# Attention with adaptive layer norm and experts on eight cores: scores and maxima of groups two to six per head, in TensorE's row halves

## The chip, the cores and the metric

One Trainium2 chip, one program on all 8 of its cores, each with 256 of the 2048 tokens as its own queries and all 2048 tokens as keys. The metric is the device time in microseconds of the slowest core.

## What is computed

The reference, cut to what matters here (float32 throughout; 2048 tokens of width 128, 16 heads of 64 dimensions, 8 experts of width 256, two of them taken per token):

```python
h = layernorm(x) * (1 + ca) + sa
q, k, v = split(h @ W_qkv)                       # 16 heads x 64
weights = softmax(q @ k.T / 8)                   # per head, over 2048 keys
x = x + ga * ((weights @ v) @ W_out)
h = layernorm(x) * (1 + cb) + sb
x = x + gb * sum over the two best experts of share * (silu(h @ W1) * (h @ W2)) @ W3
```

## The kernel before, in words

The kernel never forms keys or values. It turns the normalised tokens once (`zt`, 128 x 2048), folds the query and key weights of each head into one 128 x 128 matrix (`qk`, from `bk_pairs` and `wq_t`), and takes queries in the space of the tokens (`q`), so that a score is a product over 128 rows of `zt` and `q`. The values' weights are likewise folded with the output's (`w_vo`), and the probabilities are multiplied with the tokens themselves (`zv`). Row 0 of a turned token is 1, and row 0 of a query holds minus the query's maximum over all keys, so the maximum is subtracted by the same product.

For precision every operand of the large products is split into a high and a low part in a float32 format that TensorE takes in one pass (F32R), and each product is made of three: low x high, high x high, high x low.

The work goes in 8 groups of two heads (512 columns: 2 heads x 256 queries) of 8 steps each, so 64 steps; a step takes two tiles of 128 keys. For a step `s`:

- TensorE makes the scores in `scores` (L1382 to L1410): six products of 512 columns for the two tiles, between which it puts the maxima.
- ScalarE takes the exponential of both tiles at once (L767, 128 x 1024) and copies it to its high part (L772).
- VectorE subtracts the high part to get the low part (`low_part`, L365 to L371). GpSimd does this for steps 1 to 5 alone (`POOL_LOW`).
- Two steps later (`LAG`) TensorE makes the values: `values_high` (four products, L1438 and L1439) and `values_low` (two, L1448). Groups 0 and 7 use twice as many products of 256 columns.

Score banks are two pairs (`scores` of step s waits for the exponential of s - 2), `probs` has two slots and `p_high`/`p_low` three.

Ahead of the steps that need them run the **maxima**: a group has 16 units, each one matmul of 128 queries x 512 keys (`maximum`, L1277), alternating between two PSUM banks (`AUX`, `AUX + 1`), each reduced by VectorE (L926). `UNITS_BY_STEP` says how many units a step takes: 2 from step 8 on. When a group's units are all reduced, VectorE takes the maximum over blocks (L931), TensorE turns the result (L1289, "turn"), VectorE negates it (L947) and SyncE copies it by DMA into row 0 of the group's queries (L422).

**Later fills** are single pieces of work that a step may hold, at its end, by the table `LATER` (step: what): queries of a group (`q`, six products of 256 columns, `split_queries` L1182 to L1192), weights (`bk`, `m`, `bv`, `vo`), and, at steps `OUT_AT` = 3 and 6 of a group, the output of the group before (`out`, L1350), which VectorE divides and adds to `y` (L956, L965). All use one PSUM bank per group (`later_bank`), so a fill waits until the one before has been taken out of it (`later_fill`, L1305 to L1356).

The order on every engine is written out by hand, and each engine runs its own list strictly in order. Three places matter beside the steps:

- SyncE's list (L400 to L432): loads, then for each group the row of maxima; behind the row of group 4 it waits for the last query fill (q7, step 24) and issues the DMAs of the experts' weights `w1`, `w2`, `w3` (3 MB), which take the place of the early weights in SBUF.
- GpSimd's list: after the low parts it prepares weights; `pool.wait_ge(ffn_in, 48)` (L540) waits for the three weight DMAs; then come 8 multiplications (L545) and 24 casts and subtractions (L554, L558), and only then `second_root(0)` (L603 to L606), the root of the second norm, on which VectorE's `last_norm(0)` and TensorE's `turn_rows(0)` (L1488) depend.
- TensorE's end: `values_high(62)`, `turn_rows(0)`, `values_low(62)`, `values_high(63)`, `logits(0)`, and so on, in this order.

Of the kernel before, what the change touches and what calls it, by code (L numbers as in the profile page):

```python
# [27 lines left out]
P = 128  # L28
BANK = 512
# [18 lines left out]
UNITS_BY_STEP = [4, 2, 5, 3, 5, 5] + [3] * 2 + [2] * (STEPS - 8)  # L48
OUT_AT, LAST_OUT_AT = (3, 6), (3, 5)
SPLIT_FROM = 2  # L50
# [8 lines left out]
POOL_LOW = range(1, 6)  # L59
# [22 lines left out]
               "low0": 2, "low1": 3, "m1": 2, "low2": 3, "q1": 6, "low3": 7}  # L82
START_TAKES = ("mods", "bk_first", "own", "m_first", "z0", "q0", "bk0", "z1", "z2", "z3", "low0", "m0", "low1", "m1", "low2", "q1",
# [9 lines left out]
LATER = {2: "q2", 3: "bk1", 4: "m2", 5: "bv0", 6: "bv1", 9: "vo0", 12: "q3", 13: "m3", 15: "q4", 16: "vo1", 17: "vo2",  # L93
         20: "q5", 21: "q6", 23: "vo3", 24: "q7"}


def build_program():
# [8 lines left out]
    WQ_T = dram_in("wq_t_dram", [P, GROUPS, P])  # L106
# [15 lines left out]
    with ctx:  # L122
        x = sb("x", [P, KT, P])
        zv_high, zv_low = sb("zv_high", [P, KT, P], F32R), sb("zv_low", [P, KT, P], F32R)
        scoring = ExitStack()
        with scoring:
            zt_high, zt_low = (sb(n, [P, TOKENS], F32R, where=scoring) for n in ("zt_high", "zt_low"))
            q_high, q_low = (sb(n, [P, GROUPS * BANK], F32R, where=scoring) for n in ("q_high", "q_low"))

        up = sb("up", [P, QT, E * HID])  # L130
        up_high, up_low = sb("up_high", [P, E * HH, OWN], F32R), sb("up_low", [P, E * HH, OWN], F32R)
# [6 lines left out]
        silu_c, c_wide = sb("silu_c", [P, 2]), sb("c_wide", [P, P])  # L138
        mods = sb("mods", [P, 4])
# [9 lines left out]
        xn2 = sb("xn2", [P, QT, P])  # L149
        h_t = sb("h_t", [P, OWN])  # L150
        h_high, h_low = sb("h_high", [P, OWN], F32R), sb("h_low", [P, OWN], F32R)
        silu_g = sb("silu_g", [P, 2, BANK])
        out_t = sb("out_t", [P, OWN])
# [6 lines left out]
        with early:  # L160
            z_aug = sb("z_aug", [P, KT, P], where=early)
            wq_t = sb("wq_t", [P, GROUPS, P], where=early)
            wk, wv = (sb(n, [P, HEADS * DH], where=early) for n in ("wk", "wv"))

            bk_pairs, wout_pairs = (sb(n, [P, GROUPS, 2 * P], where=early) for n in ("bk_pairs", "wout_pairs"))
            bv_t = sb("bv_t", [P, GROUPS, P], where=early)
            qk = sb("qk", [P, GROUPS, 2 * P], where=early)
            cmat_k, cmat_v = sb("cmat_k", [P, P], where=early), sb("cmat_v", [P, P], where=early)
            qk_high, qk_low = (sb(n, [P, GROUPS - SPLIT_FROM, 2 * P], F32R, where=early) for n in ("qk_high", "qk_low"))
# [32 lines left out]
        own_split, qk_split = sem("own_split"), sem("qk_split")  # L202
# [55 lines left out]

        def step_aux(s):
            work = [("max", u) for u in range(units_by(s - 1), units_by(s))]  # L260
# [4 lines left out]

        aux = [("max", u) for u in range(START_UNITS + EARLY_UNITS)] + [("turn", 0)]
        for s in range(STEPS):
            aux += [work for work in step_aux(s) if work not in aux]
        aux_no = {work: n for n, work in enumerate(aux)}
        ring = [work for work in aux if work != ("turn", 0)]  # L270

        def unit_at(u):

            g, n = divmod(u, UNITS_G)
            h, n = divmod(n, UNITS_H)
            return g, QT * h + n % QT, n // QT
# [11 lines left out]
        def step_queries(q, s):  # L288

            g, t = divmod(s, STEPS_G)  # L290
            half = t // (STEPS_G // 2)
            if g == 0:
                return q[:, HALF * half:HALF * (half + 1)]
            if g == GROUPS - 1:
                return q[:, BANK * g:BANK * (g + 1)].rearrange("p (h t n) -> p t h n", h=2, n=P)[:, half]
            return q[:, BANK * g:BANK * (g + 1)]
# [4 lines left out]

        def aux_bank(work):
# [3 lines left out]
            n = ring.index(work)  # L306
            return psum[:, AUX + n % 2 if n >= START_UNITS else START_AUX[n % len(START_AUX)], :]

        def fill_before(work):

            if work == ("turn", 0):
# [1303 lines left out]
```

## Time and profile before

| | us |
|---|---|
| median of 3 runs | 277.85 (277.80 to 277.92) |
| the profiled execution, its own time | 277.72 |
| its span, first to last instruction, slowest core (core 4) | 276.1 |
| spans of the eight cores | 274.9 to 276.1 |
| busy in the span: TensorE / VectorE / ScalarE / GpSimd | 269.9 / 204.8 / 175.7 / 96.9 |
| mean granted TensorE clock, every core | 1.00 |

Engines in the rows: PE is TensorE's matmuls, PEld its weight loads, DVE VectorE, ACT ScalarE, POOL GpSimd, SP SyncE. L1404 is line 1404 of the kernel before. Matmuls are pipelined: the record of one goes on after the next has started, so what one costs in a row of them is the distance between two starts (or two ends), not its duration. A matmul in plain float32 leaves two records.

### The profile page before, as it was taken

The numbers are of one execution on the slowest core, as the hardware profiler recorded it, in microseconds if no ns is written. First come the engines' busy times: TensorE is split into PE (matmuls) and PEld (weight loads), VectorE is DVE, ScalarE is ACT, GpSimd is POOL, SyncE is SP. The second block draws the span as 40 slices with busy tenths as digits, with TensorE's granted clock in tenths as the row PEclk, the third lists the DMA queues.
The fourth block names the chain that finished last, engine by engine and source line by source line (L and its number), as shares of the span: only waits on it lengthen the run. The fifth ranks groups of instructions, "written<-read, shape, count | busy, mean of one in ns | idle before, by whom it ended". The sixth has DMA issues, their size and how long they took to land.

```text
span 276.1 us, 5289 instructions; the slowest of 8 cores (274.9 to 276.1 us)
## 1 busy us (share of the span) xinstructions
PE 269.9 (98%) x1503; PEld 233.0 (84%) x1503; DVE 204.8 (74%) x352; ACT 175.7 (64%) x221; POOL 96.9 (35%) x151
## 2 busy tenths in 40 slices
PE   7989999999999999999999999999999999999996
PEld 7768999998878888888888888888888889998886
DVE  4966967586868688868888899899978645475781
ACT  2595956467656766567656765666666777665761
POOL 6757395960020000000000699999600000024510
PEclk9999999999999999999999999999999999999999
DMA  6930000000000000000029100000000000000000
GB/s 148 291 80 0 2 0 2 1 0 2 0 0 4 0 0 4 0 0 2 0 108 311 42 0 0 2 0 1 4 0 0 1 2 0 2 0 4 0 1 21
DMA packets 3875, 7.17 MB, mean 26 GB/s; under 512 B 620, under 2 KB 2440, under 8 KB 3464
## 3 DMA queue, kind: packets, MB, share of 16 engines
q1 hardware_dynamic: 3560, 6.70, 8.6%
q8 instruction: 14, 0.23, 0.4%
q10 hardware_dynamic: 288, 0.13, 0.2%
q14 instruction: 13, 0.11, 0.1%
HBM read 6.69 MB, written 0.13 MB: 25 GB/s over the span
## 4 chain that ended last, share of the span: by engine, by line
PE 96%; ACT 1%; issue 1%; POOL 1%; ACTq 0%; POOLq 0%
PE psum L1407 11%; PE psum L1448 11%; PE psum L1404 11%; PE psum L1408 11%; PE psum L1438 11%; PE psum L1439 11%; PE psum L1277 10%; PE psum L1350 3%; PE psum L1146 3%; PE psum L1516 1%; PE psum L1519 1%; PE psum L1517 1%; PE psum L1535 1%; PE psum L1338 1%; PE psum L1173 1%; PE psum L1167 1%
## 5 line engine op out<-in xcount | busy, mean ns | idle before, releaser
L926 DVE TENSOR_REDUCE max_parts<-psum 128x1 f32<-128x512 f32 x128 | 87.0, 689 | 33.5 <-PE psum L1277 31.0
L767 ACT ACTIVATE probs<-psum 128x1024 f32<-128x1024 f32 x63 | 64.7, 1027 | 61.8 <-PE psum L1408 59.1
L370 DVE TENSOR_TENSOR p_low<-probs,p_high 128x1024 fp32r<-128x1024 f32 x58 | 74.7, 1287 | 10.3 <-ACT p_high L772 9.2
L772 ACT CAST p_high<-probs 128x1024 fp32r<-128x1024 f32 x63 | 66.2, 1051 | 8.8
L1404 PE MATMUL psum<-q_low,zt_high 128*128 128x512 f32 (+1 forms) x160 | 58.1, 363 | 0.0
L1407 PE MATMUL psum<-q_high,zt_high 128*128 128x512 f32 (+1 forms) x160 | 55.7, 348 | 0.0
L1408 PE MATMUL psum<-q_high,zt_low 128*128 128x512 f32 (+1 forms) x160 | 55.6, 348 | 0.0
L1438 PE MATMUL psum<-p_high,zv_high 128*128 128x512 f32 (+1 forms) x160 | 53.5, 347 | 0.0
L1439 PE MATMUL psum<-p_high,zv_low 128*128 128x512 f32 (+1 forms) x160 | 53.4, 347 | 0.0
L1277 PE MATMUL psum<-zt_high,q_high 128*128 128x512 f32 x128 | 51.3, 403 | 0.1
L1448 PE MATMUL psum<-p_low,zv_high 128*128 128x512 f32 (+1 forms) x160 | 40.5, 351 | 0.0
L1439 PEld LDWEIGHTS psum<-p_high,zv_low 128*128 128x128 f32 x160 | 30.2, 189 | 4.1
L1407 PEld LDWEIGHTS psum<-q_high,zt_high 128*128 128x128 f32 x160 | 30.2, 189 | 3.9 <-issue 0.2
L1408 PEld LDWEIGHTS psum<-q_high,zt_low 128*128 128x128 f32 x160 | 30.2, 189 | 3.9
L1438 PEld LDWEIGHTS psum<-p_high,zv_high 128*128 128x128 f32 x160 | 30.2, 189 | 3.9
L1404 PEld LDWEIGHTS psum<-q_low,zt_high 128*128 128x128 f32 x160 | 30.3, 189 | 3.3
L545 POOL TENSOR_TENSOR w<-w,gate_rows 128x256 f32<-128x256 f32 x8 | 7.7, 990 | 70.9 <-DMA w<-w_dram 70.9
L1448 PEld LDWEIGHTS psum<-p_low,zv_high 128*128 128x128 f32 x160 | 26.9, 189 | 4.3
L1277 PEld LDWEIGHTS psum<-zt_high,q_high 128*128 128x128 f32 x128 | 24.0, 188 | 4.8 <-issue 0.8
L558 POOL TENSOR_TENSOR w_low<-w,w_high 128x256 fp32r<-128x256 f32 x24 | 20.6, 862 | 0.0
L606 POOL TENSOR_TENSOR rstd<-newton,minus_half 128x1 f32<-128x1 f32 x2 | 2.1, 1060 | 48.8 <-DVE newton L1016 48.8
L554 POOL CAST w_high<-w 128x256 fp32r<-128x256 f32 x24 | 17.4, 729 | 0.1
(163 smaller groups left out, 311.7 us busy)
## 6 DMA issues: line engine op xcount, KB each, us to landing
w<-w_dram SPq DMA_DIRECT2D x3, 1024.0 KB, 10.3
x<-x_dram SPq DMA_DIRECT2D x4, 256.0 KB, 4.9
wv<-wv_dram SPq DMA_DIRECT2D x1, 512.0 KB, 9.0
wout_pairs<-wout_dram SPq DMA_DIRECT2D x2, 256.0 KB, 9.5
wmod<-wmod_dram SPq DMA_DIRECT2D x1, 256.0 KB, 6.6
wk<-wk_dram SPq DMA_DIRECT2D x1, 256.0 KB, 6.8
wq_t<-wq_t_dram SPq DMA_DIRECT2D x1, 256.0 KB, 7.5
wk<-wk_dram SPq DMA_DIRECT2D x1, 192.0 KB, 6.3
```

The costliest lines, as they stand in the source:

```text
L370: engine.tensor_tensor(p_low[:, s % SLOTS, :], probs[:, s % 2, :], p_high[:, s % SLOTS, :].bitcast(F32), ALU.subtract).then_inc(low_ok[by], 1)
L558: pool.tensor_tensor(low, w, high.bitcast(F32), ALU.subtract).then_inc(w_split, 1)
L767: act.activation(probs[:, s % 2, :], psum[:, SCORE + 2 * (s % 2):SCORE + 2 * (s % 2) + 2, :] .rearrange("p a n -> p (a n)"), ACT.Exp, scal ...
L772: act.copy(p_high[:, s % SLOTS, :], probs[:, s % 2, :]).then_inc(high_ok, 1)
L926: dve.tensor_reduce(max_parts[:, g % 2, n:n + 1], aux_bank(work), AX_X, ALU.max).then_inc(aux_taken, 1)
L1277: pe.matmul(aux_bank(work), q_high[:, col:col + P], zt_high[:, BANK * c:BANK * (c + 1)], start=True, stop=True).then_inc(aux_filled, 1)
L1404: pe.matmul(bank, zt_high[:, keys], step_queries(q_low, s), start=True, stop=False)
L1407: pe.matmul(bank, zt_high[:, keys], step_queries(q_high, s), start=False, stop=False)
L1408: ins = pe.matmul(bank, zt_low[:, keys], step_queries(q_high, s), start=False, stop=True)
L1438: pe.matmul(sums(s), zv_high[:, tile, :], high, start=(first_of_sums(s) and i == 0), stop=False)
L1439: pe.matmul(sums(s), zv_low[:, tile, :], high, start=False, stop=False)
L1448: ins = pe.matmul(sums(s), zv_high[:, tile, :], low, start=False, stop=(last_of_sums(s) and i == len(parts(s)) - 1))
```

## The change

For groups 2 to 6 (`HEAD_GROUPS`, 40 of 64 steps) the queries stay in the 64 dimensions of their head, and keys are now formed: `kb` (key weights scaled by the norm's modulation, `kb_high`, `kb_low`), and `k` = `kb` x `zt`, for each group four fills of 512 keys, of three products each, with both heads' keys one above the other in 128 rows. ScalarE takes the high part of each fill, VectorE the low part. Scores and maxima are then products over 64 rows: head 0 in rows 0 to 63, head 1 in rows 64 to 127, into different banks. A score is made of four products of 256 columns for each head (the fourth adds minus the maximum), a maximum unit pair of one product of 512 columns for each head, and VectorE reduces both banks with one instruction.

In these groups TensorE takes two steps at a time (`two_steps`): the first pairs of maxima, the scores of both steps, the second pairs, then for each step values, turns and later fills. `OUT_AT` becomes (4, 6). GpSimd also makes the low part of every fourth step from 17 to 45. Groups 0, 1 and 7 keep their form; the maxima of group 2 and part of group 3 fall into steps 5 to 15 as pairs. The folded weights of groups 2 to 6 (`m`, `bk`) are no longer made. The DMAs of the experts' weights move behind the row of group 6 and the last `vo` fill.

```diff
-UNITS_BY_STEP = [4, 2, 5, 3, 5, 5] + [3] * 2 + [2] * (STEPS - 8)
-OUT_AT, LAST_OUT_AT = (3, 6), (3, 5)
+UNITS_BY_STEP = [4, 2, 5, 3, 5, 7] + [2] * (STEPS - 6)
+OUT_AT, LAST_OUT_AT = (4, 6), (3, 5)
+HEAD_GROUPS = range(2, GROUPS - 1)
...
-START_TAKES = ("mods", "bk_first", "own", "m_first", "z0", "q0", "bk0", "z1", "z2", "z3", "low0", "m0", "low1", "m1", "low2", "q1",
+START_TAKES = ("mods", "bk_first", "own", "m_first", "z0", "q0", "bk0", "z1", "z2", "z3", "low0", "m0", "low1", "low2", "q1",
...
-LATER = {2: "q2", 3: "bk1", 4: "m2", 5: "bv0", 6: "bv1", 9: "vo0", 12: "q3", 13: "m3", 15: "q4", 16: "vo1", 17: "vo2",
-         20: "q5", 21: "q6", 23: "vo3", 24: "q7"}
+LATER = {1: ("kb", 0), 2: ("qq", 2), 4: ("bv", 0), 6: ("qq", 4), 8: ("vo", 0), 16: ("bv", 1), 24: ("vo", 1), 32: ("kb", 1),
+         40: ("vo", 2), 43: ("q", GROUPS - 1), 45: ("vo", 3)}
+LATER.update({STEPS_G * g - 13 + 2 * c: ("k", g, c) for g in HEAD_GROUPS for c in range(KEY_CHUNKS)})
+POOL_LOW = [*GATE_LOW, *range(STEPS_G * HEAD_GROUPS[0] + 1, STEPS_G * HEAD_GROUPS[-1] - 2, 4)]
...
             for g in range(1, GROUPS):
                 sp.wait_ge(neg_ok, g + 2)
...
+                if g in HEAD_GROUPS:
+                    sp.wait_ge(rows_zeroed, 1)
+                    for h, rows in enumerate(HEAD_ROWS):
+                        sp.dma_start(q_high[rows.start:rows.start + 1, BANK * g + OWN:BANK * (g + 1)].bitcast(F32),
+                                     neg_max[QT * h:QT * (h + 1), g % 2, :].bitcast(F32)).then_inc(row_in, 16)
...
-                if g == 4:
-                    sp.wait_ge(later_filled, later.index(("q", GROUPS - 1)) + 1)
+                if g == HEAD_GROUPS[-1]:
+                    sp.wait_ge(later_filled, later.index(("vo", GROUPS // 2 - 1)) + 1)
                     sp.dma_start(w1[:, :], W1).then_inc(ffn_in, 16)
...
+            for s in POOL_LOW[len(GATE_LOW):]:
+                low_part(pool, "pool", s)
             pool.wait_ge(ffn_in, 48)
...
+            def two_maxima(u):
...
+                dve.wait_ge(aux_filled, aux_no[work] + 1)
+                parts_of_heads = max_parts[:, g % 2, :].rearrange("p (h n) -> p h n", h=2)
+                dve.tensor_reduce(parts_of_heads[:, :, KEY_CHUNKS * b + c], psum[:, AUX:AUX + 2, :], AX_X, ALU.max).then_inc(aux_taken, 1)
...
+            def two_steps(s):
+                first, second, rest = two_steps_aux(s)
+                for work in first:
+                    take_aux(work)
+                if s - 1 not in POOL_LOW:
+                    low_part(dve, "dve", s - 1)
+                if by_heads(s - 1):
+                    for w in step_fills(s - 1):
+                        take_later(w)
+                for work in second:
+                    take_aux(work)
+                low_part(dve, "dve", s)
+                for work in rest[0:2]:
+                    take_aux(work)
+                for w in step_fills(s):
+                    take_later(w)
+                for work in rest[2:]:
+                    take_aux(work)
...
+            def head_keys(bank, g, c):
+                at, keys = slice(P * (g - HEAD_GROUPS[0]), P * (g - HEAD_GROUPS[0] + 1)), slice(BANK * c, BANK * (c + 1))
+                return three_products(bank, [a[:, at] for a in (kb_high, kb_low)], (zt_high[:, keys], zt_low[:, keys]))
...
+            def head_scores(s):
...
+                for i in range(2):
+                    keys = slice(P * (2 * t + i), P * (2 * t + i + 1))
+                    for n, (w, q) in enumerate(((k_low[:, g % 2, keys], q_high[:, at:at + OWN]), (k_high[:, g % 2, keys], q_low[:, low_cols(g)]),
+                                                (k_high[:, g % 2, keys], q_high[:, at:at + OWN]), (ones_r, q_high[:, at + OWN:at + BANK]))):
+                        if i == t == 0 and n == 3:
+                            pe.wait_ge(row_in, rows_landed(g))
+                        for h, rows in enumerate(HEAD_ROWS):
+                            ins = pe.matmul(psum[:, SCORE + 2 * (s % 2) + h, OWN * i:OWN * (i + 1)], w[rows, :], q[rows, :],
+                                            start=(n == 0), stop=(n == 3))
+                ins.then_inc(scored, 1)
...
+            def two_steps(s):
+                first, second, rest = two_steps_aux(s)
+                for work in first:
+                    aux_fill(work)
+                head_scores(s)
+                head_scores(s + 1)
+                for work in second:
+                    aux_fill(work)
+                for n in range(2):
+                    values_high(s + n - LAG)
+                    for work in rest[2 * n:2 * n + 1]:
+                        aux_fill(work)
+                    values_low(s + n - LAG)
+                    for work in rest[2 * n + 1:2 * n + 2]:
+                        aux_fill(work)
+                    for work in step_fills(s + n):
+                        later_fill(work)
```

ScalarE in these groups takes the fills of both steps after the exponential and copy of the second (`take_fills`). GpSimd splits the query weights of five groups (`split_query_weights`, 640 columns) and sets a stretch of the queries to zero ahead of its first low part, where it split 512 columns of `qk` before.

## Rows read from the trace of the kernel before

**Rows 1.** Stretches: us, busy of each engine (instructions), clock, DMA share, GB/s.
```profile
25.40:87.60 62.20, 62.03 (x390) 55.43 (x389) 46.84 (x71) 39.60 (x46) 26.52 (x18) 1.00 0.01 1
87.60:191.70 104.10, 104.10 (x484) 86.40 (x483) 86.17 (x122) 67.79 (x72) 37.65 (x49) 1.00 0.10 31
191.70:249.00 57.30, 57.30 (x348) 51.20 (x347) 38.65 (x59) 39.40 (x42) 7.58 (x9) 1.00 0.00 1
```

**Rows 2.** TensorE in order of time, group 3: start, us, line, operands, shape.
```profile
132.42 0.39 PE L1407 MATMUL psum<-q_high,zt_high 128*128 128x512 f32 x1
132.65 0.39 PE L1408 MATMUL psum<-q_high,zt_low 128*128 128x512 f32 x1
```

**Rows 3.** TensorE in order of time, group 7, products of 256 columns.
```profile
236.15 0.28 PE L1408 MATMUL psum<-q_high,zt_low 128*128 128x256 f32 x1
236.26 0.28 PE L1404 MATMUL psum<-q_low,zt_high 128*128 128x256 f32 x1
```

**Rows 4.** The chain that ended last: start, us, what.
```profile
43.26 0.86 PE psum L1173 x4
```

**Rows 5.** SyncE's event ahead of the three weight DMAs (first and last start).
```profile
L426 SPq EVENT_SEMAPHORE  x1: 17/17/17, 140.2 to 140.2; - x1
```

**Rows 6.** GpSimd in order of time: start, us, line, operation, what ended the idle time.
```profile
153.92 7.65 POOL L545 TENSOR_TENSOR w<-w,gate_rows 128x256 f32<-128x256 f32 x8 [70.88 <-DMA w<-w_dram]
...
196.31 1.44 POOL L558 TENSOR_TENSOR w_low<-w,w_high 128x256 fp32r<-128x256 f32 x2
246.51 1.54 POOL L606 TENSOR_TENSOR rstd<-newton,minus_half 128x1 f32<-128x1 f32 x1 [48.77 <-DVE newton L1016]
```

**Rows 7.** TensorE in order of time: first score of step 46; transposition of the second norm.
```profile
191.71 0.40 PE L1404 MATMUL psum<-q_low,zt_high 128*128 128x512 f32 x1
...
249.02 0.27 PE L1488 MATMUL psum<-ident,xn 128*128 128x128 f32 x1
```

**Rows 8.** TensorE at the start, in order of time; L1152 has 64 rows.
```profile
3.67 1.70 PE L1146 MATMUL psum<-ones,ident 128*128 128x128 f32 x7
...
7.90 0.27 PE L1146 MATMUL psum<-ones,ident 128*128 128x128 f32 x1
8.11 0.38 PE L1152 MATMUL psum<-ones,ident 64*128 64x128 f32 x2
8.11 0.49 PE L1152 MATMUL psum<-ones,ident 64*128 64x128 f32 x4
8.75 0.60 PE L1161 MATMUL psum<-silu_c,wmod 128*128 128x1 f32 x4
```

**Rows 9.** VectorE in order of time, group 2.
```profile
102.84 0.17 DVE L956 RECIPROCAL rden<-psum 128x2 f32<-128x2 f32 x1
103.18 0.61 DVE L965 SCALAR_TENSOR_TENSOR y<-psum,rden,y 128x128 f32<-128x128 f32 x2 [0.17 <-DVE rden L956]
...
111.48 0.69 DVE L994 TENSOR_TENSOR q_low<-psum,q_high 128x512 fp32r<-128x512 f32 x1 [0.83 <-ACT q_high L726]
112.09 1.28 DVE L926 TENSOR_REDUCE max_parts<-psum 128x1 f32<-128x512 f32 x2
113.29 1.22 DVE L370 TENSOR_TENSOR p_low<-probs,p_high 128x1024 fp32r<-128x1024 f32 x1
```

**Rows 10.** ScalarE in order of time, one step.
```profile
134.12 1.03 ACT L767 ACTIVATE probs<-psum 128x1024 f32<-128x1024 f32 x1 [1.44 <-PE psum L1408]
135.29 1.05 ACT L772 CAST p_high<-probs 128x1024 fp32r<-128x1024 f32 x1
```

**Rows 11.** GpSimd and VectorE in order of time, group 4.
```profile
170.58 0.74 POOL L558 TENSOR_TENSOR w_low<-w,w_high 128x256 fp32r<-128x256 f32 x1
171.26 0.40 POOL L554 CAST w_high<-w 128x256 fp32r<-128x256 f32 x1
171.58 1.22 DVE L370 TENSOR_TENSOR p_low<-probs,p_high 128x1024 fp32r<-128x1024 f32 x1
171.62 1.77 POOL L558 TENSOR_TENSOR w_low<-w,w_high 128x256 fp32r<-128x256 f32 x1
```

More of the change, by code:

```diff
@@ L257, in units_by, with works @@
             return min(START_UNITS + sum(UNITS_BY_STEP[:s + 1]), UNITS)
+        def works(units):
+            return [("max", u) if u // UNITS_G in TOKEN_GROUPS else ("pair", u) for u in units
+                    if u // UNITS_G in TOKEN_GROUPS or u % 2 == 0]
         def step_aux(s):
-            work = [("max", u) for u in range(units_by(s - 1), units_by(s))]
+            work = works(range(units_by(s - 1), units_by(s)))
             ends = [("turn", n) for n, units in enumerate(turns) if n and s and units_by(s - 2) < units[-1] + 1 <= units_by(s - 1)]
@@ L290, in step_queries @@
             g, t = divmod(s, STEPS_G)
-            half = t // (STEPS_G // 2)
+            half, at = t // (STEPS_G // 2), low_cols(g).start if q is q_low else BANK * g
             if g == 0:
@@ L340, in build_program, with queries_of, low_cols, rows_landed @@
         later_act_takes = [work for work in later if work[0] != "out"]
-        later_dve_takes = [work for work in later if work[0] in ("out", "q")]
+        later_dve_takes = [work for work in later if work[0] in ("out", "q", "qq", "kb", "k")]
+        def queries_of(g):
+            if g not in HEAD_GROUPS:
+                return ("q", g)
+            return ("kb", 1) if g == HEAD_GROUPS[-1] else ("qq", g - g % 2)
+        def low_cols(g):
+            at = sum(OWN if n in HEAD_GROUPS else BANK for n in range(g))
+            return slice(at, at + (OWN if g in HEAD_GROUPS else BANK))
+        def rows_landed(g):
+            return 16 * sum(2 if n in HEAD_GROUPS else 1 for n in range(1, g + 1))
         def sums(s):
@@ L1021, in _ @@
                         second_norm(0, n)
[L1022 to L1026 removed]
+                if by_heads(s):
+                    if s % 2 == 0:
+                        two_steps(s)
+                    continue
+                if s and by_heads(s - 1):
+                    for w in step_fills(s - 1):
+                        take_later(w)
+                for n, work in enumerate(step_aux(s)[EARLY_UNITS:] if s == 0 else step_aux(s)):
+                    take_aux(work)
                     if s == n == 0:
@@ L1294, in aux_fill @@
                     maximum(work[1])
+                elif work[0] == "pair":
+                    two_maxima(work[1])
                 else:
@@ L1360, in _ @@
             pe.wait_ge(act_took, act_takes.index("bk0") + 1)
-            query_key_weights(bank, range(1, 2)).then_inc(filled, 1)
+            query_key_weights(bank, range(1, 3)).then_inc(filled, 1)
             maximum(2)
@@ L1371, in _ @@
             maximum(7)
-            bank = fill("m1")
-            query_key_weights(bank, range(2, 4)).then_inc(filled, 1)
             maximum(8)
```

358 lines of the change are left out of this document (242 added, 116 removed).

## The prediction

> **What bounds the kernel now.** I read the head of the page first, then the stretches, then TensorE in order of time, then the queues. TensorE is busy in all but 0.2 us of 25.4 to 249.0 [rows 1], and its matmuls follow each other without a gap: one of 512 columns starts 0.23 us after the one before [rows 2], one of 256 columns 0.12 [rows 3]. So a step of groups two to six is a sum of matmuls. The 30 steps 16 to 45 check it: 30 x 14 x 0.227 = 95.3; three query fills of six 256-column matmuls 2.2; three `vo` fills of 0.86 (a fill of four records [rows 4]) 2.6; seven output fills of four records at 0.11, 3.1; four turns 0.4. That is 103.6 of the 104.1 in the row. Behind TensorE, VectorE is busy 86 of these 104 us and ScalarE 68. GpSimd looks idle, but its queue matters here: the three weight DMAs are issued from 140.2 on, land at 153.9, GpSimd works on them until 197.8, and the next thing in its queue is the root of the second norm at 246.5, which releases the transposition at 249.02 [rows 5 to 7]. It has 49 us to spare.
>
> **What the row halves cost.** This decides most. The start of the kernel has eight records of 64 rows in two halves. Four records end 0.11 us after two (8.11 + 0.49 against 8.11 + 0.38) [rows 8], so a pair takes 0.11; full 128-column records end 0.11 apart as well (four of them, 8.75 to 9.35). The halves really run at once, and I price a pair as one matmul: 0.12 at 256 columns, 0.23 at 512. But there is a price for going over. From the end of the full record (7.90 + 0.27 = 8.17) to the end of the four behind the halves (8.75 + 0.60 = 9.35) is 1.18 us, for four pairs and four records that would take 8 x 0.11 = 0.88. **In and out together cost 0.3 us.** For 512-column neighbours I take the same 0.3; at least 0, at most 0.3 plus twice the 0.16 by which such a matmul lasts (0.39) beyond its 0.23, some 0.6.
> The Trainium skill, TensorEngine Tiling (Array Packing), Key Properties, says that changing the tiling mode, and not just the tile, drains TensorE. It speaks against this change; the rows agree in kind, with their 0.3. By that page's other promise (up to 2x for row tiling) and no drain the sum would be 7.8 us lower.
>
> **TensorE, part by part, steps 16 to 45.** Scores: 8 pairs x 0.12 = 0.96 a step for 6 x 0.227 = 1.36: 28.8. Values unchanged, 40.9. Maxima: 29 pairs and 2 singles, 7.0 for 13.6. New key fills (`k`, three 512-column products, 0.68): 13 of them, 8.9. `kb` 1 with the last queries 0.6, `bv` 1 0.9, q7 0.7 (for three query fills), three `vo` 2.6, outputs 3.1, turns 0.4. Sum 93.9, with the unexplained 0.5 of before 94.4. Fifteen two-step rounds go in and out once each: 4.5. So 98.9 without stalls: 5.2 saved.
> A stall that I see coming: the output fill of t = 4 and the key fill of t = 5 share a PSUM bank, so the key fill waits until VectorE has added the output, and VectorE comes to it late. Round t = 4, counted from its start: pair of maxima filled 0.6; reduced (1024 elements; two of 512 take 1.28 [rows 9], so about 1.15) 1.8; its block maxima 2.2; low part (1.22) 3.4; key low (0.69) 4.1; second pair 5.2; low part 6.4; turned row 6.6; reciprocal, a gap and two adds (0.17, 0.17, 0.61) 7.5. TensorE is there at 0.15 + 0.23 + 1.92 + 0.23 + 0.15 + 2.72 + 0.44 + 0.11 = 6.0. Between 0 and 1.7, I take 1.4, since each piece but the first has its own row. In groups two, three, four and five (there `vo` 3): 5.6. The `kb` 1 fill, taken by ScalarE only after two steps, adds about 0.9. At t = 6 a low part is GpSimd's and the wait is 0 to 0.3. **Steps 16 to 45: 98.9 + 6.5 = 105.4, for 104.1.**
>
> **Ahead of that.** At the start the `m1` fill goes: -0.9; the third `bk0` block stood beside a wait. In steps 0 to 15 (25.4 to 87.6) these go: 11 of 22 maxima (2.5), m2 and m3 (1.7), bk1 and bv1 (1.8), q2 to q4 (2.2): 8.2. These come: seven key fills 4.8, kb0 0.9, two double query fills 1.4, and eleven pairs, each alone between full matmuls, 11 x 0.3 = 3.3: 10.4. Net +2.2. So step 46 starts at 191.7 - 0.9 + 2.2 + 1.3 = 194.3.
>
> **Other engines.** ScalarE gets 20 key copies of some 0.5 to 0.6 (half of a 1024-element one), in rounds of 6.2 us in which it has 4 x 1.05 = 4.2 of work [rows 10]: hidden; without that cover 0.6 a round. GpSimd's eight low parts (2.4 each by the ratio to its 256-element subtraction, 0.68 x 4) take 1.22 each off VectorE; the exponential two steps on waits for them, some 3 us later: hidden, and 1 us each if GpSimd was held up. The split of the query weights is ahead of the first low part, with room. Two row DMAs a group for one: they are issued at t = 5 and needed two rounds later. On SyncE's queue nothing else waits behind them but the weight DMAs.
>
> **The end.** That move is the change's largest cost. The weight DMAs now stand behind group six's row and the last `vo` fill, at the end of step 45, so at 194.3 instead of 140.2. They land 13.7 later: 208.0. GpSimd's work is 8 multiplications at 0.68 and 24 casts with subtractions at 1.04 (170.58 to 171.62 [rows 11]): 30.4 alone. It took 43.8, because each low part of VectorE holds it up by 1.0 (the subtraction at 171.62 takes 1.77 beside the low part at 171.58, against 0.74), 13 to 14 times. Steps are then 2.9 apart (24 x 0.12): 30.4 / (1 - 1/2.9) = 46.4. Done at 254.4. Behind it in GpSimd's queue stands the root: with the norm, 2.0 to the transposition (2.5 before, with a low part beside the root; between 1.5 and 2.5). So the transposition starts at 256.4 instead of 249.0; TensorE, in order, is ready at 194.3 + 57.3 - 4.0 (ten steps of cheaper scores) + 1.5 (five rounds) = 249.1 and waits 7.3. The last 27.1 us are a chain that moves as a whole: +7.4. **Against the profiled execution's 277.72 (span 276.1 and 1.6 around it; the median is 277.85, 0.13 more) that is 285.1 us, say 285.**
> The Trainium skill, SBUF — State Buffer, Who interferes with whom, says that a VectorE instruction with two SBUF inputs and a GpSimd instruction that reads SBUF block each other fully. By that rule each low part would cost GpSimd up to its whole 1.22, the stretch 52.5 and the kernel 291; the rows show 1.0, and I go by them.
>
> **The rivals.**
> A, the forecast, GpSimd's weights late: 0.61. For it speaks that even at today's pace GpSimd would be 13.7 + 46.4 + 2.0 = 62.1 behind step 46, where TensorE has 57.3.
> B, **faster**: the going over is cheap between long matmuls and the output stall doesn't come. It decides at step 46's start: before 191.7 - 4.8 = 186.9 the kernel is faster. Without the stalls it is 187.8 (a time of 278.6), without either 180.0 (270.8); without the stalls and with 0.1 for in and out it is 187.8 - 26 x 0.2 = 182.6, a time of 273.4. For it: the 0.3 is measured on 128-column records only, and after loads that were still short. Against: both must go. 0.22.
> C, the changed pace nets out, within 0.2%: 0.07. This needs a step 46 at 186.3 to 187.5.
> D, the idle 7 us lower TensorE's clock. The first records go at 0.21 each (seven in 1.70, the tail of the last included [rows 8]) and later ones at 0.11, the two levels of 1.2 and 2.4 GHz, though the profile's granted clock says 1.00 there. As much as at the start, 5.7 us at half pace, would cost 2.9: 288. 0.06.
> E, the halves don't run at once for these operands, so the change doesn't do what it says: 30 x 0.96 + 40 x 0.23 = 38 more before step 46, a time near 323. The rows are against it: 0.04.
>
> **How the numbers follow.** 285 is case A. The range: down to B's middle, 273.4 rounded to 273.5, and up to 290, which takes in D and a going over of 0.45 (26 x 0.15 = 3.9 more by step 46). Within 0.2% (0.56 us, what a measurement of this kernel can tell): C's 0.07. Slower: A, D and E, 0.71. Faster: 0.22.
>
> **What the profile after would show.** Right: the weight DMAs issued near 194; GpSimd's last `w_low` near 254 with the root directly behind it; TensorE idle 5 to 9 us before the second norm's transposition; pairs 0.12 apart and a break of about 0.15 at each change between 64 and 128 rows; in rounds t = 4 an idle of 1 to 2 us before a `k` fill. Wrong: a step 46 before 187, a GpSimd stretch below 40, no break at the halves, or no idle before the transposition.

## The result and the profile after

The changed kernel takes **300.16 us** (median; 299.55 to 300.21) where the kernel before took 277.88 beside it: 1.0798 times as long, with a 95% interval of 1.0777 to 1.0819. The forecast of 285.0 had the direction, but the result lies 10 us above the upper end of its range. The profiled execution took 300.21, its span is 297.9 (core 0, the slowest; the cores lie between 294.8 and 297.9). Each kernel also had one slow execution (312.99 and 314.1), which is left out.

The page of the kernel after: its first lines, and groups of instructions by cost (busy us, mean ns of one, idle time ahead of them and what ended most of it):

```profile
PE 275.1 (92%) x1932; PEld 225.1 (76%) x1932; DVE 199.0 (67%) x324; ACT 180.8 (61%) x236; POOL 113.6 (38%) x159
...
L1056 DVE TENSOR_REDUCE max_parts<-psum 128x2 f32<-128x1024 f32 x40 | 48.9, 1223 | 33.9 <-PE psum L1480 33.7
...
L1480 PE MATMUL psum<-k_high,q_high 64*128 64x512 f32 x80 | 19.7, 483 | 2.8 <-DVE max_parts L1056 1.5
```

TensorE is busy 92% of the span, 98% before, and VectorE less than before as well. No engine has become a bound by its work. VectorE sits idle 33.7 us until a pair of maxima is filled (L1480), and TensorE in turn waits for the reductions (L1056): the two take turns. The stretches that answer to [rows 1]:

```profile
24.85:96.90 72.05, 67.58 (x384) 54.74 (x384) 49.34 (x67) 40.37 (x48) 25.06 (x18) 0.98 0.00 1
96.90:211.15 114.25, 105.55 (x823) 81.83 (x820) 79.25 (x100) 73.44 (x85) 19.06 (x8) 1.00 0.01 1
211.15:270.63 59.48, 56.36 (x448) 49.28 (x448) 38.63 (x56) 38.81 (x42) 44.84 (x57) 1.00 0.18 54
```

All three are longer: 72.05 for 62.2, 114.25 for 104.1, 59.5 for 57.3. TensorE's busy time hides a part of it, since the record of one matmul reaches into the gap behind it. So I took the distances between the ends of matmuls that follow each other, and split each into what such a matmul takes in a row of its kind (own work), an excess of some 0.2 where 64 and 128 rows meet (going over), what goes beyond that by over 0.1 (waits), and the small rest:

| stretch, us | own work | going over | waits | rest | sum | forecast |
|---|---|---|---|---|---|---|
| before: steps 0 to 15 | 59.9 | 0 | 1.0 | 1.5 | 62.3 | |
| after | 59.2 | 4.6 (23 changes) | 5.8 | 2.4 | 72.0 | 64.4 |
| before: steps 16 to 45 | 102.5 | 0 | 0 | 1.4 | 103.9 | |
| after | 93.5 | 6.3 (30) | 12.8 | 2.0 | 114.4 | 105.4 |
| before: 46 to the transposition | 57.1 | 0 | 0.1 | 0.1 | 57.3 | |
| after | 53.1 | 1.8 (9) | 4.4 | 0 | 59.3 | 62.1 |

Own work is 13.7 less. Going over takes 12.7 of it back, and waits of 23.0, for 1.1 before, are the loss. In the first stretch some 1.4 of the rest is TensorE at a lower granted clock (last section): the cores that kept the full clock have 70.6 to 70.8 there for this core's 72.1.

**Halves and changes.** TensorE in order of time, the end of a key fill, a pair of maxima, scores, a pair, values (x2 is both halves):

```profile
149.79 0.39 PE L1359 MATMUL psum<-zt_high,kb_high 128*128 128x512 f32 x1
150.11 0.50 PE L1480 MATMUL psum<-k_high,q_high 64*128 64x512 f32 x2
150.44 0.28 PE L1639 MATMUL psum<-q_high,k_low 64*128 64x256 f32 x2
150.56 0.28 PE L1639 MATMUL psum<-q_low,k_high 64*128 64x256 f32 x2
...
152.33 0.48 PE L1480 MATMUL psum<-k_high,q_high 64*128 64x512 f32 x2
152.74 0.50 PE L1669 MATMUL psum<-p_high,zv_high 128*128 128x512 f32 x1
153.07 0.39 PE L1670 MATMUL psum<-p_high,zv_low 128*128 128x512 f32 x1
```

Score pairs follow each other at 0.12, both halves within one record of 0.28: the halves run at once, as forecast. The first pair of maxima ends at 150.61, 0.43 after the key fill (149.79 + 0.39), and the first values at 153.24, 0.43 after the last pair. In a row each would take 0.23, so a change costs 0.20, and in and out 0.40.

**The waits.** TensorE in a round t = 4 (steps 28 and 29), without the scores:

```profile
143.58 0.50 PE L1480 MATMUL psum<-k_high,q_high 64*128 64x512 f32 x2
144.01 0.50 PE L1669 MATMUL psum<-p_high,zv_high 128*128 128x512 f32 x1
144.35 0.40 PE L1670 MATMUL psum<-p_high,zv_low 128*128 128x512 f32 x1
144.58 0.39 PE L1669 MATMUL psum<-p_high,zv_high 128*128 128x512 f32 x1
144.81 0.40 PE L1670 MATMUL psum<-p_high,zv_low 128*128 128x512 f32 x1
146.56 0.27 PE L1493 MATMUL psum<-ident,max_q 128*4 128x128 f32 x1 [1.35 <-DVE max_parts L1056]
146.68 0.70 PE L1679 MATMUL psum<-p_low,zv_high 128*128 128x512 f32 x2
147.23 0.61 PE L1563 MATMUL psum<-w_vo,u_sb 128*128 128x129 f32 x4
147.59 0.47 PE L1669 MATMUL psum<-p_high,zv_high 128*128 128x512 f32 x1
```

VectorE beside it:

```profile
143.35 1.23 DVE L440 TENSOR_TENSOR p_low<-probs,p_high 128x1024 fp32r<-128x1024 f32 x1
144.49 0.68 DVE L1135 TENSOR_TENSOR k_low<-psum,k_high 128x512 fp32r<-128x512 f32 x1
145.09 1.22 DVE L1056 TENSOR_REDUCE max_parts<-psum 128x2 f32<-128x1024 f32 x1
146.22 1.22 DVE L440 TENSOR_TENSOR p_low<-probs,p_high 128x1024 fp32r<-128x1024 f32 x1
147.35 0.27 DVE L1071 TENSOR_SCALAR neg_max<-psum 4x128 fp32r<-4x128 f32 x1
147.94 0.17 DVE L1080 RECIPROCAL rden<-psum 128x2 f32<-128x2 f32 x1 [0.32 <-PE psum L1563]
148.28 0.61 DVE L1089 SCALAR_TENSOR_TENSOR y<-psum,rden,y 128x128 f32<-128x128 f32 x2 [0.17 <-DVE rden L1080]
```

The second pair is filled by 144.08 and holds **both** AUX banks. VectorE is in a low part and a key low part and comes to it at 145.09; the reduction ends at 146.31. The turned row goes into an AUX bank, so TensorE stands still from 145.21 to 146.56, with values behind it that wait for nothing. In steps 16 to 45 turns wait four times (4.9 us): three times 1.5 as here, and 0.3 behind two single units of group 7. The second pair waits for the reduction of the first four times (1.6). A key fill waits nine times (5.2) until the fill ahead of it has been taken out of their shared bank, and the last `vo` fill 1.1. Some of these, in order of time:

```profile
149.25 0.47 PE L1359 MATMUL psum<-zt_high,kb_low 128*128 128x512 f32 x1
156.82 0.47 PE L1359 MATMUL psum<-zt_high,kb_low 128*128 128x512 f32 x1 [0.61 <-DVE y L1089]
165.13 0.47 PE L1359 MATMUL psum<-zt_high,kb_low 128*128 128x512 f32 x1 [1.19 <-DVE q_low L1135]
223.69 0.47 PE L1467 MATMUL psum<-zt_high,q_high 128*128 128x512 f32 x1 [0.59 <-DVE max_parts L1047]
```

By the distance of ends, the key fill at t = 5 (149.25) is only 0.3 late, since the turn ahead of it has already let VectorE catch up; behind the output of t = 6 (156.82) it is 0.9 late, behind the `kb` 1 fill (165.13) 1.4.

In steps 46 on the units of group 7 are single again, but a round puts all four behind the scores of both steps. Three times the third waits until VectorE has reduced the first (2.0 together, the last row), and once the turn waits (1.7). In steps 0 to 15 pairs wait at 51.11 and 53.30 (2.1 together), turns 1.9, and a single unit 1.1.

The Trainium skill, Perfetto Trace Analysis, Matmuls, says that independent groups of matmuls should rotate through different PSUM banks, so that one is emptied while the next is filled. The rows agree for the pairs: single units in alternate banks are all but free of waits before (1.1 us of every kind), and pairs in both banks at once, with the turns behind them, give some 10 of the 23.0. Alternate banks alone are not enough, as the single units of steps 46 on show: with four of them in one round, they wait as well.

**The end.** GpSimd in order of time (compare [rows 6]):

```profile
224.86 7.59 POOL L633 TENSOR_TENSOR w<-w,gate_rows 128x256 f32<-128x256 f32 x8 [13.88 <-DMA w<-w_dram]
...
267.07 1.44 POOL L646 TENSOR_TENSOR w_low<-w,w_high 128x256 fp32r<-128x256 f32 x2
268.72 1.31 POOL L694 TENSOR_TENSOR rstd<-newton,minus_half 128x1 f32<-128x1 f32 x1 [0.20 <-POOL w_low L646]
```

TensorE at the same place (compare [rows 7]):

```profile
270.04 0.28 PE L1670 MATMUL psum<-p_high,zv_low 128*128 128x256 f32 x1
270.63 0.30 PE L1743 MATMUL psum<-ident,xn 128*128 128x128 f32 x1 [0.32 <-DVE xn L977]
```

The weights come late as forecast, 13.7 after step 46 began, and the root stands right behind the last `w_low`. But TensorE is late as well. It waits 0.5 here (from 270.16, where the next matmul was due, to 270.63), not 7.3.

### The profile page after: what moved, and what is told of

The parts are those of the page before. It is cut to its first block, busy times and chain, and to the rows that moved or that the text cites. A ratio compares the mean times of both kernels' runs of the same rounds, so it can differ in the third digit from the quotient of the medians.

```text
span 297.8 us, 6276 instructions; the slowest of 8 cores (294.8 to 297.9 us)
## 1 busy us (share of the span) xinstructions
PE 275.1 (92%) x1932; PEld 225.1 (76%) x1932; DVE 199.0 (67%) x324; ACT 180.8 (61%) x236; POOL 113.6 (38%) x159
## 4 chain that ended last, share of the span: by engine, by line
PE 59%; issue 12%; POOL 10%; DVE 7%; ACT 5%; DMA 4%; SPq 1%; DVEq 0%; ACTq 0%; POOLq 0%
PE psum L1639 8%; PE psum L1679 6%; PE psum L1669 6%; PE psum L1359 6%; POOL w_high L642 6%; PE psum L1670 5%; PE psum L1480 5%; DMA w<-w_dram 4%; DVE max_parts L1056 3%; POOL w L633 3%; PE psum L1320 2%; PE psum L1615 2%; ACT probs L860 2%; PE psum L1467 2%; PE psum L1618 2%
## 5 line engine op out<-in xcount | busy, mean ns | idle before, releaser
L440 POOL TENSOR_TENSOR p_low<-probs,p_high 128x1024 fp32r<-128x1024 f32 x13 | 31.0, 2382 | 141.8 <-ACT p_high L865 141.8
L865 ACT CAST p_high<-probs 128x1024 fp32r<-128x1024 f32 x63 | 66.1, 1050 | 13.6 <-PE psum L1679 4.8
L1056 DVE TENSOR_REDUCE max_parts<-psum 128x2 f32<-128x1024 f32 x40 | 48.9, 1223 | 33.9 <-PE psum L1480 33.7
L1047 DVE TENSOR_REDUCE max_parts<-psum 128x1 f32<-128x512 f32 x48 | 32.0, 686 | 8.0 <-PE psum L1467 7.5
L1615 PE MATMUL psum<-q_low,zt_high 128*128 128x256 f32 (+1 forms) x80 | 26.6, 332 | 0.0
L1618 PE MATMUL psum<-q_high,zt_high 128*128 128x256 f32 (+1 forms) x80 | 24.4, 306 | 0.0
L1619 PE MATMUL psum<-q_high,zt_low 128*128 128x256 f32 (+1 forms) x80 | 24.4, 304 | 0.0
L1639 PE MATMUL psum<-q_high,k_low 64*128 64x256 f32 x160 | 23.1, 285 | 0.0
L1639 PE MATMUL psum<-q_low,k_high 64*128 64x256 f32 x160 | 22.7, 280 | 0.0
L1639 PE MATMUL psum<-q_high,k_high 64*128 64x256 f32 x160 | 22.6, 279 | 0.0
L1480 PE MATMUL psum<-k_high,q_high 64*128 64x512 f32 x80 | 19.7, 483 | 2.8 <-DVE max_parts L1056 1.5
L1467 PE MATMUL psum<-zt_high,q_high 128*128 128x512 f32 x48 | 19.6, 419 | 2.8 <-DVE max_parts L1047 2.6
```

The costliest lines, as they stand in the source:

```text
L440: engine.tensor_tensor(p_low[:, s % SLOTS, :], probs[:, s % 2, :], p_high[:, s % SLOTS, :].bitcast(F32), ALU.subtract).then_inc(low_ok[by], 1)
L865: act.copy(p_high[:, s % SLOTS, :], probs[:, s % 2, :]).then_inc(high_ok, 1)
L1047: dve.tensor_reduce(max_parts[:, g % 2, n:n + 1], aux_bank(work), AX_X, ALU.max).then_inc(aux_taken, 1)
L1056: dve.tensor_reduce(parts_of_heads[:, :, KEY_CHUNKS * b + c], psum[:, AUX:AUX + 2, :], AX_X, ALU.max).then_inc(aux_taken, 1)
L1480: ins = pe.matmul(psum[:, AUX + h, :], q_high[rows, col:col + P], k_high[rows, g % 2, BANK * c:BANK * (c + 1)], start=True, stop=True)
L1615: pe.matmul(bank, zt_high[:, keys], step_queries(q_low, s), start=True, stop=False)
```

## The experiments

Ten kernels, each compared with the kernel before on the same chip (277.8 there each time, within 0.1).

**e1, the late weights alone.** In the kernel before, only the place of the three DMAs is changed:

```diff
-                if g == 4:
+                if g == 6:
```

> The kernel before, with the experts' weight DMAs behind the row of group 6 instead of group 4 (nothing else). My forecast's mechanism (GpSimd's weights come late and hold up the second norm's root): step 46 starts at 191.7, so the weights land near 205, GpSimd is done near 251 and TensorE's transposition moves from 249.0 to 253: 4 to 5 us slower, about 282. Rival (the tail has slack that I don't see, or the queue order doesn't matter): within 0.5 us of the kernel before.

Measured: 284.1 us, 1.0225 [1.0209, 1.0241], 6.2 more than before. TensorE in order of time on core 7, the slowest:

```profile
249.01 0.28 PE L1439 MATMUL psum<-p_high,zv_low 128*128 128x256 f32 x1
253.75 0.36 PE L1488 MATMUL psum<-ident,xn 128*128 128x128 f32 x1 [4.46 <-DVE xn L867]
```

The stretches around it (the number ahead of the last two is the granted clock):

```profile
249.00:251.00 2.00, 0.29 (x3) 0.08 (x1) 0.00 (x0) 0.21 (x1) 2.00 (x5) 1.00 0.00 0
251.00:253.00 2.00, 0.00 (x0) 0.00 (x0) 0.00 (x0) 0.00 (x0) 1.80 (x4) 1.00 0.00 0
253.00:255.00 2.00, 1.25 (x6) 1.28 (x7) 1.37 (x4) 0.00 (x0) 0.15 (x1) 0.71 0.00 0
255.00:257.00 2.00, 2.00 (x12) 2.00 (x11) 0.79 (x2) 0.30 (x1) 0.00 (x0) 0.50 0.04 12
```

The weights landed at 207.8 and GpSimd was done at 252.4: a stretch of 44.6. So the transposition came 4.7 later, and then the granted clock was 0.71 and 0.50 (0.50 is the level of 1.2 GHz) in the stretches 253 to 255 and 255 to 257, so that the chain to the end took 28.6 for 27.1. Together that is the 6.2. The mechanism of the forecast is real and costs this much where TensorE is on time.

**e2, going over alone.** In the kernel before, every second unit of the maxima in steps 16 to 45 is made of 64 rows only. Nothing else changes; these maxima are those of half the rows.

```diff
+                rows = slice(0, DH) if 54 <= u < 114 and u % 2 == 0 else slice(0, P)
-                pe.matmul(aux_bank(work), q_high[:, col:col + P], zt_high[:, BANK * c:BANK * (c + 1)], start=True, stop=True
+                pe.matmul(aux_bank(work), q_high[rows, col:col + P], zt_high[rows, BANK * c:BANK * (c + 1)], start=True, stop=True
```

> The kernel before, but in steps 16 to 45 every second unit of maxima multiplies only rows 0 to 63 (it leaves out the other 64 rows of these 30 products), so that TensorE goes over to 64 rows and back 30 times and does nothing else differently. Theory of the going over as read in the trace after (0.42 for in and out between 512-column products): 12 to 13 us slower, about 290. My forecast's 0.3: 9 us. A rival by which the going over costs only where two halves are loaded: no change.

Measured: 289.98 us, 1.0436 [1.0419, 1.0454]: 12.1 us for 30 times in and out, **0.40 each**. TensorE in order of time:

```profile
129.96 0.39 PE L1409 MATMUL psum<-q_high,zt_low 128*128 128x512 f32 x1
130.28 0.50 PE L1278 MATMUL psum<-zt_high,q_high 64*128 64x512 f32 x1
130.71 0.50 PE L1405 MATMUL psum<-q_low,zt_high 128*128 128x512 f32 x1
131.04 0.39 PE L1408 MATMUL psum<-q_high,zt_high 128*128 128x512 f32 x1
```

The ends are 130.35, 130.78, 131.21, 131.43: 0.43, 0.43, 0.22. The engine has its operands and buffers here, so it is the change of rows itself, and not a wait, that costs 0.20 each way. The weight loads of the last full matmul before, of the half one and of the one behind it show where it may go:

```profile
129.74 0.19 PEld L1409 LDWEIGHTS psum<-q_high,zt_low 128*128 128x128 f32 x1
130.28 0.18 PEld L1278 LDWEIGHTS psum<-zt_high,q_high 64*128 64x128 f32 x1 [0.35 <-issue]
130.71 0.19 PEld L1405 LDWEIGHTS psum<-q_low,zt_high 128*128 128x128 f32 x1 [0.24 <-issue]
```

The load of L1409 begins at 129.74, 0.22 ahead of its matmul (129.96), while the one before still runs. At both changes the load begins only with its own matmul (130.28, 130.71). A load lasts 0.19, about what a change costs; that the one is the cause of the other fits, but isn't shown. The bounds of the forecast (0 to 0.6) held this, its value of 0.3 was too low.

**e3, VectorE's reductions cut.** The changed kernel, but each reduction reads 64 of its 512 columns, so the maxima are those of an eighth of the keys. TensorE's work stays the same.

```diff
-                dve.tensor_reduce(max_parts[:, g % 2, n:n + 1], aux_bank(work), AX_X, ALU.max).then_inc(aux_taken, 1)
+                dve.tensor_reduce(max_parts[:, g % 2, n:n + 1], aux_bank(work)[:, 0:DH], AX_X, ALU.max).then_inc(aux_taken, 1)
...
-                dve.tensor_reduce(parts_of_heads[:, :, KEY_CHUNKS * b + c], psum[:, AUX:AUX + 2, :], AX_X, ALU.max).then_inc(aux_taken, 1)
+                dve.tensor_reduce(parts_of_heads[:, :, KEY_CHUNKS * b + c], psum[:, AUX:AUX + 2, 0:DH], AX_X, ALU.max).then_inc(aux_taken, 1)
```

> The kernel after, but VectorE reduces only 64 of the 512 columns of each bank of maxima (it leaves out the other columns, so the maxima are smaller than the true ones). That takes 1.0 us off VectorE for each pair and frees the two banks at once. Theory of the waits (TensorE waits for the reduction of a pair that holds both banks, and for VectorE's queue behind it; some 18 us before step 46): step 46 starts near 195 instead of 211, and only then does GpSimd's late chain bind, with 4 to 7 us of idle TensorE before the transposition: a time of 283 to 287. Theory that the loss is the going over and more work on TensorE: at most 3 us less than after, 297.

Measured: 289.98 us, 1.0423 [1.0394, 1.0451], 10.2 less than the kernel after; I had expected 283 to 287. A pair's reduction now takes 0.28 for 1.22, a single unit's 0.22 for 0.69, and step 46 starts at 199.0 for 211.1: 12.1 are gone. 1.1 of them lie ahead of step 0 (24.85 and 23.75), and some 1.4 are the clock in group 0, which doesn't fall here. TensorE now overtakes GpSimd and stands idle 2.4 before the transposition (258.4 on core 2), and behind that the granted clock is 0.67 and 0.50 in the stretches 259 to 261 and 261 to 263. TensorE's waits, counted as in the table, are 2.3, 8.0 and 1.7, for 5.8, 12.8 and 4.4. In steps 16 to 45 turns and second pairs wait no more (they had 6.5), but the key fills now wait 7.4 for 5.2. So some half of the waits came from how long the reductions keep the banks and VectorE. The edit shortens those of single units too, so it doesn't tell the two apart. And with these waits gone the late weights show.

**e8, the same with 8 multiplications less on GpSimd.** e3, and the gate is left out of the third weights:

```diff
-            for e in range(E):
-                w = w3[:, HH * e:HH * (e + 1), :]
-                pool.tensor_tensor(w, w, gate_row, ALU.mult).then_inc(w3_ok, 1)
...
-            pool.wait_ge(w3_ok, E)
```

> The short reduction (VectorE reduces 64 of 512 columns of each bank of maxima) and, besides, GpSimd's eight multiplications of the third weights by the gate left out (so the experts' output is not gated), 7.6 us less in GpSimd's late chain. Against the short reduction alone (289.98): if GpSimd's late weights cost the 2.7 us of idle TensorE seen there and a lowered clock behind it, about 4 us faster, 286. If they cost nothing, the same time.

Measured: 285.16 us, 1.0271 [1.0254, 1.0288], 4.8 less than e3. The transposition starts at 256.2 and the granted clock is 1.00 everywhere. The two profiled executions are 3.7 apart: 2.2 is the wait, and 1.4 the end behind it, which takes 28.5 at the lowered clock and 27.1 at the full one. The other 1.1 between the medians isn't shown.

**e4, GpSimd's eight low parts given back to VectorE.**

```diff
-POOL_LOW = [*GATE_LOW, *range(STEPS_G * HEAD_GROUPS[0] + 1, STEPS_G * HEAD_GROUPS[-1] - 2, 4)]
+POOL_LOW = [*GATE_LOW]
```

> The kernel after, with the eight low parts from step 17 on by VectorE again and not by GpSimd. Theory that VectorE's queue sets the rounds' length: each of the eight rounds gets up to 1.2 us longer, 4 to 9 us slower than after, 304 to 309. Theory that TensorE's own work sets it: no change, 300.

Measured: 306.7 us, 1.1052 [1.1022, 1.1082]: 6.5 more than after, and TensorE's waits in steps 16 to 45 are 19.4 for 12.8. Eight times 1.22 of work moved onto VectorE, which was busy 79 of 114 us, and two thirds of it came out as TensorE's time. So VectorE need not be full for TensorE to feel it: what counts is what stands ahead of the work that TensorE waits for. 4.7 of these waits stand in a new place, four times ahead of values that wait for ScalarE's high part (L865).

**e6, every second low part by GpSimd** instead of every fourth (the last number of the same line is 2 for 4).

> The kernel after, with GpSimd making every second low part from step 17 to 45 (15) instead of every fourth (8). VectorE's low part leaves the rounds t = 0 and t = 4. Theory of VectorE's queue: the waits before the turned maxima (4.9 us in four rounds) and before the second pair (1.6) fall to near nothing, 4 to 7 us faster than after, 293 to 296. Rival (GpSimd's low part of 2.4 us is itself late, or holds up VectorE's): no gain or slower.

Measured: 297.19 us, 1.0693 [1.0672, 1.0714], 3.0 less than after, where I had expected 4 to 7. The turns' waits fell from 4.9 to 2.2; the key fills' stayed at 5.2 and the second pairs' at 1.6.

**e5, the output ahead of the values** in a round, so that it is emptied before the key fill comes; VectorE adds it ahead of the second low part.

```diff
+                outs = [work for work in step_fills(s) if work[0] == "out"]
+                for work in outs:
+                    later_fill(work)
                 for n in range(2):
...
-                        later_fill(work)
+                        if work not in outs:
+                            later_fill(work)
```

> The kernel after, with the output fill of steps 4 and 6 of a group made ahead of the round's values instead of between them, and added by VectorE ahead of its second low part. Theory of the shared bank (the key fill waits until VectorE has added the output, 5 us before step 46): those waits fall below 2 us, step 46 starts 3 us earlier and the time is about 297. Theory that VectorE's load sets the round whatever its order: no more than 1 us.

Measured: 298.72 us, 1.0750 [1.0734, 1.0766], 1.4 less than after, a miss by half. On core 0, whose granted clock stayed at 1.00, the key fills' waits fell from 5.2 to 2.4 and the turns' from 4.9 to 0.8, but 6.5 us of wait now stand ahead of the output fill. Most of the wait on the same late VectorE had only moved.

**e7, e5 and e6 together.**

> The kernel after with both edits: output fills early and every second low part by GpSimd. If the two waits are separate the gains add: 8 to 10 us, 290 to 292, with TensorE then 1 to 3 us idle before the second norm's transposition, as GpSimd's weights begin to bind. If both are one (VectorE's queue) it is no better than the better of the two. In neither case is it faster than the kernel before, since 46 goings over at 0.42 cost 19 us.

Measured: 294.5 us, 1.0600 [1.0582, 1.0618], 5.7 less than after where the two apart gave 4.4, and less than the 8 to 10 expected. I had expected TensorE to stand 1 to 3 us before the transposition here; it didn't. GpSimd was done by 259.4, and the root waited for the norm.

**e9, most waits gone:** the edits of e3, e5, e6 and e8 together, with what e3 and e8 leave out.

> The kernel after without its waits on VectorE and GpSimd: VectorE reduces 64 of 512 columns of each bank of maxima, output fills are early, every second low part from step 17 on is GpSimd's, and the third weights are not multiplied by the gate (so the maxima are smaller than the true ones, and the experts' output is not gated). What is left is TensorE's own work and the going over. Theory of the account (46 goings over at 0.42, 19 us, against 12 to 13 us saved in products): 278 to 281, no faster than the kernel before even with every wait gone. Theory that the form with halves would win if only it didn't wait: below 275.

Measured: 281.45 us, 1.0133 [1.0119, 1.0147]. Its stretches on core 7, the slowest, at round numbers next to steps 16 and 46 and the transposition:

```profile
25.00:91.00 66.00, 64.79 (x379) 52.50 (x379) 30.02 (x65) 39.64 (x46) 24.83 (x18) 1.00 0.01 1
91.00:195.00 104.00, 101.70 (x824) 81.64 (x824) 45.29 (x93) 73.45 (x85) 34.99 (x15) 1.00 0.01 1
195.00:252.00 57.00, 55.74 (x445) 48.86 (x446) 32.67 (x55) 38.42 (x42) 38.39 (x50) 1.00 0.18 57
```

VectorE is busy 45 of 104 us, and **the plan is still 3.7 slower than the kernel before**. By the account of above, steps 16 to 45 have 93.5 of own work, 6.0 of going over, 3.4 of waits and a rest of 1.1, 104.0 for 103.9: the 9.0 of own work that the halves save go into the changes and the waits that are left. Steps 0 to 15, where each pair stands alone between full matmuls, take 67.1 for 62.2, of which 4.6 are going over and 2.3 waits.

This is not the form without its waits. 8.2 us of them are left (2.3, 3.4 and, from step 46 on, 2.5), where the kernel before has 1.1. Without them e9 would take some 273 us, an estimate that subtracts them from 281.45, so that a form in halves that never waits is not ruled out as the faster one. It would have to keep its reductions whole, and the 8 multiplications: GpSimd is done at 245.3 here, 7.0 ahead of the transposition, and they take 7.6. No run tests it. The 19 us that the expectation puts on going over is too much: the table has 62 changes, 31 times in and out, 12.7 us. The time fell near the expected one because waits stayed.

**e10, the low parts alone.** In the kernel before, GpSimd makes the low parts of steps 17 to 33, every fourth.

```diff
-POOL_LOW = range(1, 6)
+GATE_LOW = range(1, 6)
+POOL_LOW = [*GATE_LOW, *range(17, 34, 4)]
...
+            for s in POOL_LOW[len(GATE_LOW):]:
+                low_part(pool, "pool", s)
```

> The kernel before, with the low parts of steps 17, 21, 25, 29 and 33 by GpSimd, the second part of the change by itself. TensorE sets the pace there and waits for neither engine: no change, within 0.3 us. Rival (a low part of 2.4 us instead of 1.2 comes late for the exponential two steps on, or for the values): up to 1 us for each, 5 us slower.

Measured: 277.84 us, 1.0006 [0.9997, 1.0015]. No change: this part of the edit is free and gives nothing where TensorE doesn't wait for VectorE.

None of the versions run here is faster than the kernel before.

## Why the forecast was wrong in size

Against the forecast's 285.1, the profiled execution's 300.2 is made of +8.0 by step 16, +8.9 in steps 16 to 45, -2.6 from there to the transposition, +0.2 behind it, and +0.7 outside the span (2.3 for 1.6), which stays unexplained.

- **Own work: right.** A pair as one matmul, 0.12 and 0.23, held, and steps 16 to 45 have 93.5 of own work for 93.9. A plain round (t = 2) takes 6.3 for 6.2.
- **Going over: mis-sized.** "In and out together cost 0.3 us" is 0.40 (e2), and 0.42 in the table (6.3 for 15 rounds). That is 1.8 more in steps 16 to 45 and 1.3 more ahead. The 0.3 was read at 128-column records; of the two bounds, the upper one was nearer. The Trainium skill, TensorEngine Tiling (Array Packing), Key Properties, says that a change of the tiling mode drains TensorE. The trace agrees as far as it shows: in e2 each change costs 0.20 with nothing else in play.
- **Stalls: the step that failed.** It had 6.5 in steps 16 to 45 and none ahead of them or behind; there were 12.8, 5.8 and 4.4 (before: 0, 1.0 and 0.1). The fills that share a bank do wait, 6.2 in all for 6.5, but not where the sum had them, so that the agreement is luck: its four waits of 1.4 at t = 4 were three of 0.3 and one of 1.1 (`vo` 3), 1.9 for 5.6; `kb` 1 cost 1.4 for 0.9; at t = 6, put at 0 to 0.3, a key fill waited 0.5 to 0.9; and behind `vo` 1 and `vo` 2, not in the sum, 0.5 each. What it missed is that a pair takes both AUX banks and gives them back only when one reduction of 1.22, and all that VectorE has ahead of it, is over. The forecast's own timetable for t = 4 had VectorE reduce the second pair from 4.1 to 5.2 and the turn filled behind it; TensorE reaches the turn at about 0.15 + 0.23 + 1.92 + 0.23 + 0.15 + 0.91 = 3.6. The 1.6 between them stood in its own numbers (the rows have 1.5), and the sum only looked at the last meeting of the two engines, which the turn's wait then all but removed. Pairs and the turns behind them make some 10 of the 23.0. e3 takes the waits at turns and second pairs away (step 46 comes 12.1 earlier), e4 (+6.5) and e6 (-3.0) move them with what VectorE has ahead of its reductions.
- **Steps 46 on** had no stall in the sum: the single units of group 7, four in a round, and their turn waited 3.7 of the table's 4.4. No run isolates this part.
- **The first stretch** was summed as work alone. It has 5.8 of waits, 4.0 of them at pairs and turns, and on this core some 4 us at half the clock, which cost some 1.4.
- **The weights' move: right alone, hidden in the whole.** They land 13.7 after step 46, and e1 gives 4.7 for the move, and 6.2 with the clock. In the kernel after, GpSimd's stretch is 43.7 for the forecast's 46.4: VectorE's low parts come 3.2 apart instead of 2.9, and each still holds it up by 1.0 of its 1.22, so a full blocking (52.5) is not what the rows show. TensorE arrives 21 us later than before, so only 0.5 of waiting is left. "The change's largest cost" was thus wrong for this kernel. The largest are the waits, 23 us in the table. By the forecast's own signs, the root right behind the last `w_low` and the pairs 0.12 apart were there; TensorE's idle of 5 to 9 us ahead of the transposition and of 1 to 2 ahead of the key fill at t = 5 were not.
- **The rivals.** B (faster) fell: it needed cheap changes and no stall, and a change in and out costs 0.40, the waits 23. e9, with most waits gone, is still slower, but has 8.2 of them left. E fell with the 0.12. D's mechanism, an idle that lowers the clock, came, but in group 0, and in e1 and e3 ahead of the transposition; beside A it should not have been a case of its own but a part of A's price. C didn't occur.
- **The range** summed a single stall with its own bounds. No term stood for meetings of VectorE and TensorE other than the one found.

## What to carry to other kernels

When two short pieces of work are joined into one that fills both of two alternating banks, ask for every later user of these banks when the reader gives them back, and run the timetable of both engines through the whole round, not only to the meeting that looks latest. Price a change between row halves and full rows from an experiment or from the upper bound, and count the changes: here 62 of them ate 12.7 of the 13.7 us saved. Long stretches of halves pay: own work and going over together are 2.7 less than before in steps 16 to 45, and 3.9 more in steps 0 to 15, where each pair stands alone. A cost that is real alone (the late weights) may vanish behind a larger one; it returns, with the clock's part, as soon as that one is mended.

## What the runs showed of the hardware that was not expected

The change of rows costs about 0.20 in each direction between 512-column matmuls, whether a pair (after) or a single half (e2) stands between.

The granted clock falls after idles that are short. The kernel after, core 0, stretches around group 0's last maxima (the granted clock stands ahead of the last two numbers):

```profile
50.00:52.00 2.00, 0.89 (x5) 0.68 (x6) 1.09 (x3) 0.30 (x1) 2.00 (x2) 1.00 0.00 0
52.00:54.00 2.00, 1.21 (x9) 0.80 (x8) 1.63 (x3) 0.00 (x0) 1.85 (x5) 1.00 0.04 12
54.00:56.00 2.00, 1.32 (x10) 1.10 (x10) 1.37 (x2) 1.02 (x1) 2.00 (x1) 0.91 0.00 0
56.00:58.00 2.00, 2.00 (x11) 2.00 (x11) 0.05 (x1) 1.04 (x1) 1.86 (x2) 0.50 0.00 1
```

TensorE had waited 1.26, 0.79 and 0.68 us for VectorE and then worked on without a gap, at half the clock, to about 59.5. The five other cores had the same waits and a mean clock of 1.000; the cores with the drop (0, 1 and 3) have spans of 297.8 to 297.9, the others 294.8 to 296.5, and the slowest core is the metric. Why one core falls and another doesn't stays open. In e1 the wait ahead of the transposition, 2.6 to 4.5 us by core, did it on all eight cores. In e3 one of 2.4 to 3.1 did it on seven, and the eighth, which waited 1.4, kept the full clock. The 0.5 us ahead of the transposition after did not do it either.
